# Routed experts: rows fetched and results sent tile by tile through an index table, in place of sorted scratch arrays

## The diff under test

The zeroed scratch is gone, and with it the fills during the cross attention. The normalized rows go to HBM once, in token order (1 MB). A table of 128 rows by 128 tiles holds for each slot the number of its pair, and zero where the slot is empty. It is a sum of 64 matrix products: for every token tile and each of its 8 choices, VectorE makes one matrix that marks the row within the tile and one that marks the tile with the pair's number, and TensorE accumulates the products in PSUM. This is placed between the units of the shared part. An empty slot's index is out of bounds and its row is not moved. Then each tile is gathered by an indirect DMA eight tiles ahead, and its result is scattered by another to the pair's own row in HBM, from where eight plain loads of 1 MB bring all results back. The weights of the pairs, found by VectorE in one burst before the first routed tile, are now found for one token tile after every eighth routed tile. The sums are taken from two token tiles in turn.

```diff
             sp.dma_start(before[:], d["before"]).then_inc(const_in, 16)
             sp.dma_start(const[:], d["sort_rows"]).then_inc(const_in, 16)
+            sp.dma_start(pair[:], d["pair_rows"]).then_inc(const_in, 16)
             sp.dma_start(ws[:], d["L0_shared"].rearrange("s p n -> p s n")).then_inc(shared_in, 16)
+            sp.dma_start(x_rows.rearrange("(t p) n -> p t n", p=P), xn[:]).then_inc(rows_out, 16)
             sp.wait_ge(tiles_known, 1)
             for j in range(SLOTS):
                 load_weights(j)
-            sp.wait_ge(scattered, 16 * TILES * K)
-            for n in range(X_RING):
-                load_rows(n)
-            for j in range(ROUTED_TILES):
-                sp.wait_ge(y_ready, j + 1)
-                if j + SLOTS < ROUTED_TILES:
-                    load_weights(j + SLOTS)
-                if j % LOAD == 0 and j and j // LOAD + X_RING - 1 < LOADS:
-                    load_rows(j // LOAD + X_RING - 1)
-                n = j // STORE
-                tiles = tiles_of(n, STORE)
-                if j == tiles.stop - 1:
-                    at = tiles.start % LOAD
-                    rows = grouped(y_rows)[j // LOAD][:, at:at + STORE]
-                    sp.dma_start(rows, y[:, n % Y_RING]).then_inc(stored[n % Y_RING], 16)
+            for j in range(SLOTS, ROUTED_TILES):
+                sp.wait_ge(down_done, SHARED + j - SLOTS + 1)
+                load_weights(j)
             for s in range(Y_RING):
-                sp.wait_ge(stored[s], 16 * ((STORES - s + 1) // Y_RING))
+                sp.wait_ge(stored[s], 16 * uses(Y_RING, s))
+            for t in range(TILES):
+                if t >= BACK:
+                    sp.wait_ge(added, K * (t - BACK + 2 - t % 2))
+                rows = y_rows[t * P * K:(t + 1) * P * K, :].rearrange("(p k) n -> p (k n)", p=P)
+                sp.dma_start(yt[:, t % BACK].rearrange("p k n -> p (k n)"), rows).then_inc(back[t % BACK], 16)
 
...
         @block.gpsimd
         def _(pool):
-            pool.wait_ge(net.cleared, 16 * CLEARS)
-            pool.wait_ge(slots_known, 1)
-            for n in range(TILES * K):
-                pool.indirect_dma_start(x_rows, bass.IndirectOffsetOnAxis(ap=slot_i[:, n:n + 1], axis=0), xn[:, n // K, :],
-                                        None).then_inc(scattered, 16)
-            for s in range(Y_RING):
-                pool.wait_ge(stored[s], 16 * ((STORES - s + 1) // Y_RING))
-            for n in range(TILES * K):
-                if n >= RING:
-                    pool.wait_ge(added, n - RING + 1)
-                pool.indirect_dma_start(yt[:, n % RING, :], None, y_rows,
-                                        bass.IndirectOffsetOnAxis(ap=slot_i[:, n:n + 1], axis=0)).then_inc(back[n % RING], 16)
+            def gather(j):
+                s = j % X_RING
+                if j >= X_RING:
+                    pool.wait_ge(turned, j - X_RING + 1)
+                pool.indirect_dma_start(xt[:, s], None, x_rows, bass.IndirectOffsetOnAxis(ap=to_token[:, j:j + 1], axis=0), bounds_check=TOK - 1, oob_is_err=False).then_inc(x_in[s], 16)
+
+            def scatter(j):
+                s = j % Y_RING
+                pool.wait_ge(y_ready, j + 1)
+                pool.indirect_dma_start(y_rows, bass.IndirectOffsetOnAxis(ap=to_pair[:, j:j + 1], axis=0), y[:, s],
+                                        None, bounds_check=TOK * K - 1, oob_is_err=False).then_inc(stored[s], 16)
+
+            nc.gpsimd.memset(xt[:], 0.0).then_inc(rows_out, 1)
+            pool.wait_ge(rows_out, 17)
+            pool.wait_ge(index_known, 1)
+            for j in range(X_RING):
+                gather(j)
+            for j in range(ROUTED_TILES):
+                if j + X_RING < ROUTED_TILES:
+                    gather(j + X_RING)
+                scatter(j)
...
+            def index(t):
+
+                pe.wait_ge(ones_made, 2 * t + 2)
+                for k in range(K):
+                    last = nc.tensor.matmul(table, of_row[:, t % 2, k], of_tile[:, t % 2, k], start=(t == k == 0),
+                                            stop=(t == TILES - 1 and k == K - 1))
+                last.then_inc(ones_used, 1)
...
             for n in range(-3, UNITS):
-                if n + 3 == SHARED:
-                    pe.wait_ge(slots_known, 1)
-                    pe.wait_ge(tiles_known, 1)
                 if SHARED <= n + 3 < UNITS:
                     turn(n + 3)
                 if 0 <= n + 2 < UNITS:
                     gate_up(n + 2)
+                if 0 <= n + 1 < TILES:
+                    index(n + 1)
                 if 0 <= n + 1 < UNITS:
                     turn_hidden(n + 1)
                 if n >= 0:
...
+            link(nc.vector.tensor_scalar(slot_i[:, 0], slot[:].rearrange("p t k -> p (t k)"), -1.0, None, ALU.add))
+            nc.vector.tensor_scalar(slot_i[:, 1], slot_i[:, 0], 7, None, ALU.logical_shift_right).then_inc(chain, 1)
+            link_two = nc.vector.tensor_scalar(slot_i[:, 2], slot_i[:, 0], P - 1, None, ALU.bitwise_and)
+            done[0] += 1
+            link(link_two)
+            link(nc.vector.tensor_copy(place[:], slot_i[:, 1:3]))
             dve.wait_ge(owner_turned, 1)
...
+
+            def ones(t):
+
+                if t >= 2:
+                    dve.wait_ge(ones_used, t - 1)
+                for k in range(K):
+                    n = t * K + k
+                    ins = nc.vector.tensor_scalar(of_tile[:, t % 2, k], pair[:, PAIRED:], place[:, 0, n:n + 1], pair[:, n:n + 1],
+                                                  ALU.is_equal, ALU.mult)
+                ins.then_inc(ones_made, 1)
+                nc.vector.tensor_tensor(of_row[:, t % 2], spread(pair[:, PAIRED:].unsqueeze(1), (P, K, P)),
+                                        spread(place[:, 1, t * K:(t + 1) * K].unsqueeze(2), (P, K, P)), ALU.is_equal).then_inc(ones_made, 1)
+
+            def index():
+
+                dve.wait_ge(ones_used, TILES)
+                link(nc.vector.tensor_scalar(to_pair[:], table, -1.0, None, ALU.add))
+                link(nc.vector.tensor_scalar(to_pair[:], to_pair[:], 2 * TOK * K - 1, None, ALU.bitwise_and))
+                nc.vector.tensor_scalar(to_token[:], to_pair[:], 3, None, ALU.logical_shift_right).then_inc(index_known, 1)
...
                     nc.vector.tensor_tensor(net.x[:, o], net.x[:, o], y_ps[o % 2][:, 0:D], ALU.add).then_inc(shared_added, 1)
                     return
                 j = n - SHARED
-                s = j // STORE
-                if s >= Y_RING:
-                    dve.wait_ge(stored[s % Y_RING], 16 * (s // Y_RING))
-                nc.vector.tensor_copy(y[:, s % Y_RING, j % STORE], y_ps[o % 2][:, 0:D]).then_inc(y_ready, 1)
+                if j >= Y_RING:
+                    dve.wait_ge(stored[j % Y_RING], 16 * (j // Y_RING))
+                nc.vector.tensor_copy(y[:, j % Y_RING], y_ps[o % 2][:, 0:D]).then_inc(y_ready, 1)
...
             for n in range(-3, UNITS):
                 if SHARED <= n + 3 < UNITS:
-                    if n + 3 == SHARED:
-                        for t in range(TILES):
-                            find_weights(t)
                     take_rows(n + 3)
+                if 0 <= n + 2 < TILES:
+                    ones(n + 2)
+                if n + 2 == TILES:
+                    index()
                 if 0 <= n + 2 < UNITS:
                     multiply(n + 2)
                 if n >= 0 and (n >= SHARED or n % 2):
                     take_output(n)
+                if n >= SHARED and n % 8 == 0 and (n - SHARED) // 8 < TILES:
+                    find_weights((n - SHARED) // 8)
             dve.wait_ge(weighted, TILES)
             dve.wait_ge(shared_added, TILES)
             for n in range(TILES * K):
-                t, k = n // K, n % K
-                dve.wait_ge(back[n % RING], 16 * (n // RING + 1))
-                if k:
-                    dve.wait_ge(added, n)
-                nc.vector.scalar_tensor_tensor(net.x[:, t, :], yt[:, n % RING, :], weight[:, t, k:k + 1], net.x[:, t, :], ALU.mult,
+                t, k = 2 * (n // (2 * K)) + n % 2, n // 2 % K
+                if k == 0:
+                    dve.wait_ge(back[t % BACK], 16 * (t // BACK + 1))
+                else:
+                    dve.wait_ge(added, n - 1)
+                nc.vector.scalar_tensor_tensor(net.x[:, t, :], yt[:, t % BACK, k], weight[:, t, k:k + 1], net.x[:, t, :], ALU.mult,
                                                ALU.add).then_inc(added, 1)
             dve.wait_ge(added, TILES * K)
...
-        routed_x, routed_y = (nc.dram_tensor(n, (CLEARS * CLEAR_TILES * P, D), F32, kind="Internal").ap()
-                              for n in ("routed_x", "routed_y"))
+        routed_x = nc.dram_tensor("routed_x", (TOK, D), F32, kind="Internal").ap()
+        routed_y = nc.dram_tensor("routed_y", (TOK * 8, D), F32, kind="Internal").ap()
...
+    pairs = 8 * np.arange(TOK).reshape(TILES, P, 1) + np.arange(1, 9)
```

(68 more changed lines are left out.)

7 lines of the change are left out of this document (removed).

## What the kernel has to compute

```python
rw = _route(x, gate_w, gate_bias)      # 1024 x 64, 8 nonzeros in each row
def _mlp(x, gw, uw, dw):
    return jax.nn.silu(x @ gw.T) * (x @ uw.T) @ dw.T
expert_out = jax.vmap(lambda g, u, d: _mlp(x, g, u, d))(Wg, Wu, Wd)
routed = jnp.einsum('eth,te->th', expert_out, rw)
shared = _mlp(x, Sg, Su, Sd)
out = routed + shared
```

## The kernel as it stood

| | |
|---|---|
| time, median of 3 runs | 4626.18 us (4622.71 to 4634.62) |
| span of the profiled execution | 4638.8 us |
| TensorE busy | 3918.2 us (84%) |
| VectorE busy | 2215.6 us (48%) |
| ScalarE busy | 1766.8 us (38%) |
| GpSimd busy | 680.3 us (15%) |
| bytes moved by DMA | 330.32 MB, mean 71 GB/s |

### Its profile

One profiled execution on the slowest core, in us unless ns is written; L12 is line 12 of the kernel. 1 busy time (PEld: TensorE's weight loads), 2 busy tenths in 40 slices (PEclk: granted clock), 3 DMA queues, 4 the chain that ended last, 5 costly groups with the idle time before them and its releaser, 6 DMA issues. The chain is left out here.

```text
span 4638.8 us, 142149 instructions
## 1 busy us (share of the span) xinstructions
PE 3918.2 (84%) x64206; PEld 3075.8 (66%) x64206; DVE 2215.6 (48%) x4131; ACT 1766.8 (38%) x3676; POOL 680.3 (15%) x393
## 2 busy tenths in 40 slices
PE   7999998744995499999966889999963789999988
PEld 5777776533774288888734567777742668878865
DVE  4545554442443455555464355555525255555533
ACT  3444444210221244544422345445432244444431
POOL 1111110123002311111040011111103011111100
PEclk9999999766998699999987899999976899999988
DMA  2111210023996211111030111111013611111100
GB/s 81 52 62 65 65 56 28 17 76 103 343 350 226 85 39 39 39 40 44 12 92 20 31 51 39 44 38 38 31 27 114 210 60 39 39 39 39 33 10 32
DMA packets 109046, 330.32 MB, mean 71 GB/s; under 512 B 31680, under 2 KB 55760, under 8 KB 101632
## 3 DMA queue, kind: packets, MB, share of 16 engines
q1 hardware_dynamic: 98800, 299.61, 19.5%
q0 software_dynamic: 6912, 18.88, 1.3%
q10 hardware_dynamic: 2736, 2.75, 0.2%
HBM read 261.80 MB, written 51.00 MB: 67 GB/s over the span
## 5 line engine op out<-in xcount | busy, mean ns | idle before, releaser
L657 DVE TENSOR_REDUCE x_pm<-banks 128x4 f32<-128x1536 f32 (+2 forms) x512 | 935.4, 1827 | 694.1 <-PE banks L558 694.1
L759 ACT ACTIVATE x_pl<-banks 128x384 f32<-128x384 f32 x1536 | 628.8, 498 | 744.5 <-PE banks L541 744.4
L481 POOL TENSOR_TENSOR x_cl<-xnT,x_ch 128x1601 fp32r<-128x1601 f32 x116 | 386.3, 3330 | 2215.0 <-ACT x_ch L774 2215.0
L764 ACT ACTIVATE x_kT<-banks,x_bk 128x384 f32<-128x384 f32 (+2 forms) x512 | 305.1, 596 | 537.8 <-PE banks L569 537.8
L581 PE MATMUL banks<-x_wh,x_ch 128*128 128x256 f32 (+1 forms) x1664 | 490.8, 295 | 0.0
L541 PE MATMUL banks<-x_q,x_kT 32*128 32x128 f32 x13312 | 482.3, 277 | 4.3 <-issue 4.0
L558 PE MATMUL banks<-x_kT,x_q 32*128 32x384 f32 (+2 forms) x4096 | 459.0, 513 | 14.1 <-DVE x_v L689 9.0
L581 PE MATMUL banks<-x_wh,x_cl 128*128 128x256 f32 (+1 forms) x1664 | 469.0, 282 | 0.0
L581 PE MATMUL banks<-x_wl,x_ch 128*128 128x256 f32 (+1 forms) x1664 | 467.6, 281 | 0.0
L569 PE MATMUL banks<-x_ch,x_wh 128*128 128x384 f32 (+2 forms) x1024 | 410.8, 401 | 44.9 <-DVE x_cl L740 44.1
L541 PEld LDWEIGHTS banks<-x_q,x_kT 32*128 32x128 f32 x13312 | 436.6, 185 | 7.1 <-issue 4.5
(11 more groups left out here) (369 smaller groups left out, 5484.5 us busy)
## 6 DMA issues: line engine op xcount, KB each, us to landing
xnT<-in_ctxT SPq DMA_DIRECT2D x120, 800.5 KB, 4.4
e_w<-in_L_pack SPq DMA_DIRECT2D x127, 608.0 KB
e_w<-in_L_pack SPq DMA_DIRECT2D x21, 1154.0 KB
routed_x<-x_zero SPq DMA_DIRECT2D x16, 1024.0 KB, 9.1
e_xt<-routed_x SPq DMA_DIRECT2D x16, 1024.0 KB, 7.8
routed_y<-e_y SPq DMA_DIRECT2D x32, 512.0 KB, 7.5
a_swap<-a_raw SPq DMA_DIRECT2D x64, 128.0 KB, 2.3
actT<-in_ctxT SPq DMA_DIRECT2D x8, 800.5 KB, 4.3
```

What stands on the lines that cost most here:

```text
L481: nc.gpsimd.tensor_tensor(cl[:, u, k, 0:CTX], staged(b, k), ch[:, u, k, 0:CTX], ALU.subtract).then_inc(low_done, 1)
L657: nc.vector.tensor_reduce(pm[:, c, :, g], src[:, :, 0:hi - lo], AX.X, ALU.max).then_inc(max_done, 1)
L759: nc.scalar.activation(probabilities(c, j, lo, hi).rearrange("p t q -> p (t q)"), mine[j][:, 0:(hi - lo) * P], ACT.Exp).then_inc(exp_done, 1)
L764: nc.scalar.activation(kT[:, c, lo:hi], mine[1 if g == 0 and inside(b if c else b - 1) else 0][:, 0:hi - lo], ACT.Identity, bias=col[:, c: ...
```

## A guess before measuring

In the routed tiles it took TensorE as busy throughout, with GpSimd's two indirect DMAs a tile slightly slower after the change. Terms of -68 + 17 - 43 = -94 us led from 4626 to 4535 us, range 4500 to 4610 us.

## Measured

The edit saved 2.9% of the run time.

The changed kernel takes 4487.94 us (median of 4 runs, 4484.18 to 4493.30) against 4624.44 us of the kernel before in the same session (4 runs, 4619.70 to 4634.62): a ratio of 0.9708, 95% interval 0.969 to 0.9725, some 136 us less. The forecast was 4535 us with a range from 4500 to 4610 us: the right way, but about 47 us too little.

A forecast was written before the change was run, and what follows sets the result against it.

The forecast's parts named there:

- ran under other work and give nothing: Zero fills of the scratch, outside the expert stage: their removal was claimed to gain nothing, as other work covered them.
- the forecast's sum: Expert stage: first product, loop and tail together, -68 + 17 - 43 = -94 us.
- An earlier first product: Start of the routed tiles: without scatters and weight burst, the first routed product starts near 1067 us, 68 us earlier.
- The loop: The 127 routed tiles: GpSimd's two indirect DMAs need 2.56 to 2.65 us a tile against TensorE's 2.47; 17 us more.
- The tail: After the routed tiles: 31 us of sums, with last scatter and first load about 44 us, was 87; 43 us less.
- The rival: Routed loop: indirect DMAs delay TensorE's signals; 1.5 us more a tile adds 190 us, near 4720 us; slower: 0.19.

## Looking back

### Why the prediction was wrong in size

**The step that failed** is the sentence that the removed fills of the scratch "ran under other work and give nothing". The 16 fills of 1 MB, during the cross attention of layer 0, had cost about 48 us: that stage fell from 794.8 to 747.2 us, though none of its computation was changed. With the fills put back into the changed kernel, into an array that nothing reads, it took 798.9 us. It is the main cause of the gap between the forecast 91 us and the measured 136 us. By the profiles the gain is made of these 48 us and of 110 us in the expert stage (the forecast's sum had 94), less some 11 us that later stages gave back: 147 us, of which the medians confirm 136. By the medians, each against the kernel before in its own session, the fills put back cost about 56 us.

**How the fills cost time.** They waited for nobody and nobody waited for them, so no wait names them. The sign of them was the idle time of TensorE with no releaser ahead of its densest group of instructions, 104 products with weights of 32 columns, some 14 ns apart: 43.4 us in the kernel before, 8.9 us without the fills, 42.4 us with the fills back. That is 34.5 us of the 47.6. The other 13.0 us are longer busy time of TensorE for the same products (716.0 against 703.0 us), as the granted clock went to 0.50 after such a stop. In the kernel before a fill went out right behind a load of the context, and both were in flight when a dense group ran. The same 16 fills sent a few us ahead of a load, and over before the dense group, cost 6.9 us in place of 51.7; 1 MB loads in the fills' place cost 28.4 us; and pieces of 128 KB around every load cost 51.2 us again, with a stop after seven of eight loads and none between, where no dense group ran. So it is neither the bytes, nor writing, nor the length of one transfer by itself. What TensorE waited for were its own instructions. The profile of the kernel before counts 510 instruction packets of 8.36 MB together, about 16 KB each; at each of 34 stops in six kernels one of them is recorded 2.2 to 2.9 us before the product with which TensorE goes on. That the packet came late because a load and a fill held the same DMA engines fits all of this, but is inferred, and whether a fill alone in a dense group would do it was not run. The Trainium skill, page "Runtime: NRT & Kernel Launch", section "Instruction fetch mechanics", says that instructions come in blocks of 16 KiB by a DMA queue of the sequencer's own, and the trace agrees with the size and with the queue, which is listed apart. The same section calls the fetching hidden, as the issue of instructions is slower than the fill; where a load and a fill are in flight in a dense group, the measured idle time speaks against that.

**An earlier first product.** The forecast had the first routed product 68 us earlier, without the 64 scatters and the burst of weight finding; measured were 69.3 us. Between the index and that product TensorE worked on the last shared units and waited for nothing. Finding the pairs' weights in one burst again cost 13.2 us of it, close to the 13.7 us gap that the burst left before.

**The loop.** 17 us more were forecast for two indirect DMAs of GpSimd a tile; it was 11.0 us more. GpSimd takes 2.66 us for the two, TensorE 2.47 to 2.49 us a tile; the forecast set that against 2.47 us, but the loop before had taken 325.1 us for 127 tiles, 2.56 us each. That the issue is the bound, and not DMA at a busy share of 0.9, was shown twice: without every second gather the stage was 14.0 us shorter, with the loads of weights halved only 1.6 us.

**The tail.** 43 us less were forecast, 51.7 us measured. The forecast allowed 13 us beside the sums, of which 7 us were left. With the results brought back by 64 indirect gathers in place of eight plain loads, the stage was 55.7 us longer. So the loads made that gain; 64 sums of 0.48 us, 31 us, are what is left of the tail.

**The rival fell.** Before, products begun at 1070.24 us released ScalarE only at 1090.33 us while the scatters ran, and the forecast feared the same in the loop. With 254 indirect DMAs in it the longest such wait was 3.0 us. What made those signals late in the kernel before was not tried and stays open. So do the 10.6 us by which the stages behind the experts were longer in the profile of the changed kernel; in the other runs of its family the next cross attention took 777.8 to 786.9 us, against 776.6 us in the kernel before.

**What was left in the change.** After its first nine gathers GpSimd waits for the first result, while its issue bounds the loop. With 24 buffers for gathered rows and 20 for results, in place of 8 and 8, the loop ran at TensorE's pace and the kernel took 4475.09 us, 15 us less than the changed kernel in the same session. With the 24 alone it gained 5.1 us in the stage, because the scatters fell behind.

### What to carry to other kernels

A transfer that nobody waits for is not free: look for idle time of TensorE that has no releaser, in the stage where the transfer runs and above all in dense groups of small instructions, and see whether an instruction packet is recorded just before the engine goes on. Before dropping the transfer, try it a few us away from the loads beside it and from the dense group. Count the indirect DMAs of a loop at their issue time (1.3 us each here) beside the other engines, and if they bound it, start them early and give both of their rings the depth to carry the backlog. Scattering results to their final order, once, while the loop runs, turns the way back into plain large loads.

### What the runs showed of the hardware

- TensorE mostly stopped 4 to 7 us after a load of 800 KB that had another transfer right beside it, for 0.8 to 3.5 us, in the middle of equal instructions. A transfer of 1 MB ahead of a load landed in 3.8 us and caused hardly a stop; right behind a load it landed in 9.0 us.
- At each of 34 such stops of TensorE an instruction packet of 16 KB was recorded 2.2 to 2.9 us before the product with which it went on.
- An indirect DMA with half of its rows out of bounds took GpSimd 0.98 to 1.03 us and 0.30 us to the next, no less than the 0.95 and 0.30 us of a full one: unmoved rows save bytes, not issue time.
- Cutting a transfer in pieces with waits between them, on the queue that also issues the stage's loads, cost 216.6 us: the waits stood in the loads' way.
